# The scale of a weight row and its reciprocal, made on GpSimd in place of VectorE

### What does this kernel compute?

```python
xn = _layernorm(x, axis=-1)
s = _L0_attn_ref(xn, ...)      # (xn @ Wbr @ Wbs -> butterfly of 8 levels) @ Wcr @ Wcm + D * xn
g = _silu(_L0_ffn_ref(xn, weight, bias))
x = x + s * g

# of _L0_ffn_ref, the weight of 2048 x 2048:
w_max = jnp.clip(jnp.max(jnp.abs(weight), axis=1, keepdims=True), 1e-08, None)
w_scale = w_max / QMAX                                             # QMAX = 127
w_q = jnp.clip(jnp.round(weight / w_scale), QMIN, QMAX).astype(jnp.int8)
```

### Which lines change?

After VectorE's reduce of a weight block, the two small operations that follow (clip and multiply by 1/127; reciprocal) move to GpSimd. The second becomes a power with the exponent -1, read from a new one-column constant, and a new semaphore `g_ws` tells ScalarE when it is there. In GpSimd's queue the scales of blocks 0 and 1 stand ahead of the loop over the loads, that of block n-2 behind the load of block n (and behind the power that stands in the same pass), and the last two behind the loop. The counts of the constants' semaphore go up by one.

```diff
         exn = sb("exn", [128, 2])
+        exm = sb("exm", [128, 1])
...
+        g_ws = sem("g_ws")
...
             def quant(oc):
-                scalar.wait_ge(d_ws, 3 * oc + 3)
+                scalar.wait_ge(g_ws, 2 * oc + 2)
...
             vector.memset(exn[:], -0.5).then_inc(d_cst, 1)
+            vector.memset(exm[:], -1.0).then_inc(d_cst, 1)
...
                 vector.reduce_max(out=wstat[:, oc, 0:1], in_=stg[oc % NS][:], axis=AX.X,
                                   apply_absolute_value=True).then_inc(d_ws, 1)
-                vector.wait_ge(d_ws, 3 * oc + 1)
-                vector.tensor_scalar(out=wstat[:, oc, 1:2], in0=wstat[:, oc, 0:1], scalar1=1e-8,
-                                     scalar2=1.0 / 127.0, op0=ALU.max,
-                                     op1=ALU.mult).then_inc(d_ws, 1)
-                vector.wait_ge(d_ws, 3 * oc + 2)
-                vector.reciprocal(out=wstat[:, oc, 2:3], in_=wstat[:, oc, 1:2]).then_inc(d_ws, 1)
...
-            gpsimd.wait_ge(d_cst, 7)
+            def wscale(oc):
+                gpsimd.wait_ge(d_ws, oc + 1)
+                gpsimd.tensor_scalar(out=wstat[:, oc, 1:2], in0=wstat[:, oc, 0:1], scalar1=1e-8,
+                                     scalar2=1.0 / 127.0, op0=ALU.max,
+                                     op1=ALU.mult).then_inc(g_ws, 1)
+                gpsimd.wait_ge(g_ws, 2 * oc + 1)
+                gpsimd.tensor_tensor(out=wstat[:, oc, 2:3], in0=wstat[:, oc, 1:2], in1=exm[:],
+                                     op=ALU.pow).then_inc(g_ws, 1)
+
+            gpsimd.wait_ge(d_cst, 8)
+            wscale(0)
+            wscale(1)
             for oc in range(NS, NT):
                 wload(oc)
                 if oc == 5:
                     power(0)
                 if oc == 9:
                     power(1)
+                wscale(oc - 2)
+            wscale(NT - 2)
+            wscale(NT - 1)
```

More of the change, by code:

```diff
@@ L258, in _ @@
             evict(5, wsm[:], ffnps[0:64, 512:576])
-            scalar.wait_ge(d_cst, 7)
+            scalar.wait_ge(d_cst, 8)
             for oc in range(NT):
@@ L303, in _ @@
                                         op=ALU.is_equal).then_inc(d_cst, 1)
-            vector.wait_ge(d_cst, 5)
+            vector.wait_ge(d_cst, 6)
             vector.tensor_copy(out=ident16[:], in_=ident[:]).then_inc(d_cst, 1)
@@ L462, in _ @@
             tensor.wait_ge(ab_ld, 16)
-            tensor.wait_ge(d_cst, 7)
+            tensor.wait_ge(d_cst, 8)
             tensor.matmul(ffnps[0:64, 0:32], ones32[0:1, 0:64], abuf[:],
```

### What did one profiled run look like?

One profiled execution on the slowest core, in us unless ns is written; L12 is line 12 of the kernel. 1 busy time (PEld: TensorE's weight loads), 2 busy tenths in 40 slices (PEclk: granted clock), 3 DMA queues, 4 the chain that ended last, 5 costly groups with the idle time before them and its releaser, 6 DMA issues.

```text
span 613.9 us, 8642 instructions; the slowest of 8 cores (610.8 to 613.9 us)
## 1 busy us (share of the span) xinstructions
PE 538.2 (88%) x3008; PEld 262.0 (43%) x3008; DVE 489.9 (80%) x539; ACT 376.9 (61%) x336; POOL 62.6 (10%) x88
## 2 busy tenths in 40 slices
PE   0227385599999999999999999999999999999995
PEld 0026253444444444444444444444444444444442
DVE  0578897678888888888888888888888888888855
ACT  0277766866666666666666666666666666666621
POOL 3011110001111111111111111111111111111100
PEclk9999677689999999999999999999999999999999
DMA  8838496236565565566567566565566566543414
GB/s 250 238 137 219 154 289 230 69 78 141 173 176 167 175 170 171 172 170 169 173 176 171 167 172 176 167 177 168 175 177 168 170 176 171 171 157 104 104 68 138
DMA packets 81052, 102.41 MB, mean 167 GB/s; under 512 B 70322, under 2 KB 70386, under 8 KB 70898
## 3 DMA queue, kind: packets, MB, share of 16 engines
q1 hardware_dynamic: 71600, 51.39, 35.2%
q0 software_dynamic: 6992, 49.82, 22.1%
q10 hardware_dynamic: 2418, 0.66, 0.5%
HBM read 52.05 MB, written 33.55 MB: 139 GB/s over the span
## 4 chain that ended last, share of the span: by engine, by line
PE 81%; DVE 10%; issue 3%; DMA 3%; ACT 2%; DVEq 0%; ACTq 0%
PE ffnps L530 71%; DVE wstat L331 4%; PE zps L519 4%; DMA wcrS<-Wcr 3%; PE zps L508 3%; PE tps L496 2%; DVE wT L348 1%; DVE stats L353 1%; DVE wq L342 1%; ACT zs L245 1%; DVE y L389 0%; ACT y L292 0%; ACT wq L205 0%; ACT wT L210 0%; DVE wstat L334 0%
## 5 line engine op out<-in xcount | busy, mean ns | idle before, releaser
L530 PE MATMUL ffnps<-wT,xT 128*128 128x512 f16 x2016 | 449.4, 381 | 0.0
L530 PEld LDWEIGHTS ffnps<-wT,xT 128*128 128x128 f16 x2016 | 195.8, 98 | 235.9 <-issue 5.1
L245 ACT ACTIVATE zs<-zps,stats 128x1024 f16<-128x1024 f32 x64 | 67.8, 1110 | 165.5 <-PE zps L519 165.5
L389 DVE SCALAR_TENSOR_TENSOR y<-ffnps,stats,brep 128x1024 f16<-128x1024 f32 x63 | 80.7, 1281 | 15.6 <-PE ffnps L530 15.5
L353 DVE TENSOR_REDUCE stats<-q 128x1 f32<-128x2048 f32 x32 | 72.9, 2278 | 8.9 <-ACT q L223 8.9
L410 DVE TENSOR_TENSOR ub<-zs,ub 128x2048 f32<-128x2048 f16 x31 | 71.1, 2293 | 3.6 <-DVE zs L407 0.5
L223 ACT ACTIVATE q<-ub,stats 128x2048 f32<-128x2048 f32 x32 | 64.1, 2004 | 3.0
L230 ACT ACTIVATE xn<-v,stats 128x2048 f16<-128x2048 f16 x32 | 63.6, 1987 | 0.0
L220 ACT ACTIVATE q<-ub 128x2048 f32<-128x2048 f32 x32 | 61.0, 1906 | 0.1
L496 PE MATMUL tps<-ident,wq 128*128 128x128 f16 x256 | 27.2, 292 | 37.4 <-DVE wq L342 37.1
L251 ACT ACTIVATE y<-y 128x2048 f16<-128x2048 f16 x31 | 59.1, 1908 | 0.0
(11 more groups left out here) (70 smaller groups left out, 228.4 us busy)
## 6 DMA issues: line engine op xcount, KB each, us to landing
ub<-u SPq DMA_DIRECT2D x32, 1024.0 KB, 7.9
out<-ub POOLq DMA_DIRECT2D x31, 1024.0 KB, 4.2
stg<-Wff POOLq DMA_DIRECT2D x16, 1024.0 KB, 7.0
wbrS<-Wbr ACTq DMA_DIRECT2D x1, 512.0 KB, 26.8
wcm<-Wcm POOLq DMA_DIRECT2D x2, 256.0 KB, 17.5
xT<-v SPq DMA_TRANSPOSE x32, 4.8
out<-ub SPq DMA_DIRECT2D x1, 512.0 KB, 3.6
out<-ub SPq DMA_DIRECT2D x2, 256.0 KB, 3.1
```

The lines of the kernel that those rows point to most:

```text
L245: scalar.activation(out=zs[:, c % 2, h * 1024:(h + 1) * 1024], in_=zps[:, h * 1024:(h + 1) * 1024], func=ACT.Identity, scale=st(c, XS)).th ...
L389: vector.scalar_tensor_tensor(out=y16[:, c % 2, h * 1024:(h + 1) * 1024], in0=ffnps[:, h * 1024:(h + 1) * 1024], scalar=st(c, XS), in1=bre ...
L530: mm = tensor.matmul(ffnps[:, og * 512:(og + 1) * 512], xT[:, c % NX, t, :], wT[:, t, og * 512:(og + 1) * 512], start=(t == 0), stop=(t == ...
```

### How long did it take before?

| what | value |
|---|---|
| time, median of 3 runs (lowest to highest) | 616.18 us (615.75 to 618.18) |
| the profiled execution: its time, and the span of its slowest core | 615.55 us, 613.9 us |
| spans of the 8 cores | 610.8 to 613.9 us |
| TensorE matmul busy | 538.2 us, 88% |
| VectorE busy | 489.9 us, 80% |
| ScalarE busy | 376.9 us, 61% |
| GpSimd busy | 62.6 us, 10% |
| first and last reduce of a weight block start at | 29.3 us, 108.9 us |
| chain that ended last: TensorE, VectorE | 81%, 10% of the span |
| reduce of a weight block, in that chain | 4% of the span |

### Did it help?

The kernel needs nearly the same time, 0.43% more.

The kernel after takes 618.43 us in the median of 12 executions, where the kernel before takes 615.64 us in 12: a ratio of 1.0043, 95% interval 1.0033 to 1.0052, or 2.6 us more. (In two of the 12 executions of after the cores of one die were slowed and the kernel took 720 us; every ratio here leaves such executions out.) The profiled execution took 619.24 us, its slowest core 617.7 us.

A forecast was written before the change was run, and what follows sets the result against it. The prediction took weight preparation ahead of the FFN matmuls as the bound. Terms +1.1 (first block), +2.6 (powers), +1.1 (last block), -1.8 (shorter VectorE cycle) and +1 (write-back waits) summed to about +4 us: 620.0 us, range 616.8 to 623.8.

The forecast's parts named there:

- The longer way to the quantizer: After a block's reduce the scale crosses to GpSimd and back, so the quantizer starts 1.6 to 2.1 us after it, before 0.68.
- VectorE's relief: On VectorE, reduce's end to next write-back goes from 0.47 to about 0.1 us, saving up to 0.37 us a block.
- A delay in the preparation reaches the end undiminished: In weight preparation ahead of the FFN matmuls: TensorE is busy almost throughout behind it, so a delay should reach the end.
- The quantizer starts 0.9 to 1.4 us later: ScalarE's quantizer after each reduce: starts 1.6 to 2.1 us after it instead of 0.68, through the hop to GpSimd.
- The first block delays the row moments by 1.1 us: At the first weight block, ahead of the first row moments: the later quantizer adds 1.1 us.
- The two powers stand behind a scale and cost 1.3 us each: At the two first rows, the power queues on GpSimd behind a later-reduced block's scale: 1.3 us, twice, +2.6.
- The last block costs 1.1 us: At the last weight block of the preparation: the longer way through GpSimd adds 1.1 us.
- The shorter VectorE cycle gives back 1.8 us: Between first and last block: about 0.3 us back in some six blocks (-1.8); write-backs waiting for the quantizer take +1.
- The way to the other side: GpSimd makes both operations in under 0.8 us, VectorE's saving wins, kernel near 615.0 us; faster by over 0.5%: 6%.

### Why the forecast had the direction right and a part of the mechanism missing

The main cause of the loss is GpSimd's queue. GpSimd takes its instructions in order, and the scale of a block, put between its weight loads and its powers, makes both wait until VectorE has reduced that block. With the scales still on GpSimd, but the two powers and five weight loads moved ahead of them, the kernel took 615.02 us, 0.9991 of the kernel before (0.9982 to 1.0000). With the change as it stands it is 1.0043. And with GpSimd doing the same work at the same places in its queue, while VectorE kept its own operations and nobody waited for GpSimd's, it was 1.0058 (1.0046 to 1.0070). The order in the queue thus accounts for all of the loss. The longer way to the quantizer and VectorE's relief about cancel: the kernel without either is at 1.0058, the one with both at 1.0043, and their intervals overlap, so the relief is at most slightly the larger.

The forecast was 620.0 us, 3.8 us more than the 616.18 us it started from, in a range of 616.8 to 623.8. Measured were 618.43 us, inside the range and 2.8 us over the median of the kernel before. It gave 62% to a loss of over 0.5%; the loss was 0.43%, so the outcome it held likeliest did not occur, and the one it gave 32%, within 0.5%, did. Taken by its terms, on the slowest cores of the two profiled executions, from the first reduce to the first product of the recurrent part (89.1 us before, 92.0 after, so +2.9):

- *A delay in the preparation reaches the end undiminished.* Right: behind that product the spans are 495.5 and 495.7 us.
- *The quantizer starts 0.9 to 1.4 us later.* Nearly right, at its lower end: it starts 1.3 us after the reduce at the first block and 1.6 to 1.7 us at the others looked at, where it was 0.6 to 0.7. The first operation on GpSimd takes 0.23 to 0.65 us, the power 0.56 to 1.0.
- *The first block delays the row moments by 1.1 us.* Too large: 0.6 us.
- *The two powers stand behind a scale and cost 1.3 us each.* Right: VectorE waited 1.63 us for each, and from the reduce in front to the next it took 6.87 us where it had been 5.72, so 1.15 us each. (The forecast read 1.6 us from the end of that reduce to the power's use in the kernel before; it is 1.7 us, 45.05 less 43.31.) Before, then after:

```profile
41.02 2.29 DVE L331 TENSOR_REDUCE wstat<-stg 128x1 f32<-128x2048 f32 x1
...
46.74 2.28 DVE L331 TENSOR_REDUCE wstat<-stg 128x1 f32<-128x2048 f32 x1
```

```profile
42.35 2.29 DVE L334 TENSOR_REDUCE wstat<-stg 128x1 f32<-128x2048 f32 x1
...
49.22 2.28 DVE L334 TENSOR_REDUCE wstat<-stg 128x1 f32<-128x2048 f32 x1
```

- *The last block costs 1.1 us.* Right: from the last reduce to the recurrent product it is 10.49 us where it was 9.50.
- *The shorter VectorE cycle gives back 1.8 us, 0.3 us in each of six blocks, and waits for the quantizer take 1 us of that again, so 0.8 us net.* Too small by 1.2 us. Seven steps from one reduce to the next gave back 2.0 us net (8.03 to 7.36 us, 8.02 to 7.36 and 12.04 to 11.33). The waits came about as forecast, 0.35 us at four of the seven steps, 1.4 us in all. But a step without such a wait became 0.5 us shorter (3.46 to 3.53 us where it was 4.01), because VectorE's 0.47 us behind a reduce went altogether.
- *What was missing: the weight loads.* The forecast put the powers behind the scales, but not the loads, which stand in the same queue; a late load was no term of its sum. The load of block 10 went out at 78.17 us, when its buffer had been free since 73.58 (71.49 + 2.09, the quantizer of block 6). VectorE then waited 5.1 us for two blocks, and TensorE behind it:

```profile
78.17 0.61 POOL L589 DMA_DIRECT2D stg<-Wff  x1
...
91.93 2.29 DVE L334 TENSOR_REDUCE wstat<-stg 128x1 f32<-128x2048 f32 x1 [3.89 <-DMA stg<-Wff]
...
96.70 2.29 DVE L334 TENSOR_REDUCE wstat<-stg 128x1 f32<-128x2048 f32 x1 [1.23 <-DMA stg<-Wff]
...
100.02 1.51 PE L493 MATMUL tps<-ident,wq 128*128 128x128 f16 x16 [2.53 <-DVE wq L339]
```

This is the timeline of after: the reduce of block 10 waits 3.89 us for a load issued 13.8 us earlier, and the transposes on TensorE wait 2.53 us for that block's write-back. From the start of the first feed-forward half (the first 32 feed-forward matmuls, which TensorE runs within the preparation) to the reduce of block 12 it took 11.3 us where it had been 10.3, so +1.0. The 5.1 us of waits cost no more, in part because the kernel before had VectorE wait there too, 3.09 us for transposes on TensorE that stand behind the first feed-forward half:

```profile
96.25 0.69 DVE L348 COPY wT<-tps 128x1024 f16<-128x1024 f16 x1 [3.09 <-PE tps L496]
```

With the loads of input tiles 2 and 3 held back these two waits went, blocks 13 to 15 waited in their place, and the kernel took 618.77 us, as the change did.

The sum of the measured terms is 0.6 + 2.3 + 1.0 - 2.0 + 1.0 = +2.9. That the forecast total of about +4 came near is in part luck: its costs were 0.9 us too high and its gain 1.2 us too low, and that stood in for the 1.0 us of the loads that it did not see. How much late loads can weigh shows in the kernel in which the powers alone were moved ahead: VectorE, now faster, waited 8.85 us for one block, and the kernel took 622.02 us, ratio 1.0089. With five loads moved ahead as well it was 0.9991.

The way to the other side that the forecast named, both operations in under 0.8 us, did not occur: from the first one's start to the power's end it is 1.0 to 1.4 us. Their length was not what cost the time anyway: with loads and powers ahead of them the same operations cost the kernel nothing.

The Trainium skill says in "PSUM — Partial Sum Buffer", section "Engine vs sequencer instructions", that the queues of ScalarE, VectorE and GpSimd are strictly first in, first out. The trace agrees: the load of block 10 goes out directly behind the scale in front of it, 4.6 us after its buffer came free.

### What carries over to other kernels?

An engine with little work is not free to take more if it also issues loads: each wait put into its queue holds back every transfer and every small result behind it. So before moving an operation, write down what stands behind it in the new queue, when its inputs are ready and when those behind it could have started, and put transfers whose buffers are free, and results that others wait for, ahead of it. When one such delay is mended and the time gets worse, look for a second in the same queue before giving up the idea.

### What did the runs show of the hardware?

The durations of the small operations on GpSimd go with what VectorE does at the time. On the slowest core of after the first one (128x1) takes 0.23 to 0.25 us where VectorE reduces 32-bit data or rests, and 0.58 to 0.65 us where it overlaps VectorE's 16-bit write-back; the power of one column takes 0.56 us, and 0.98 us where the write-back starts just ahead of it. One place in after where both happen, in its timeline:

```profile
80.38 0.23 POOL L615 TENSOR_SCALAR wstat<-wstat 128x1 f32<-128x1 f32 x1 [1.60 <-DVE wstat L334]
80.56 0.75 DVE L339 TENSOR_SCALAR wq<-wq,wstat 128x2048 f16<-128x2048 f16 x1 [0.35 <-ACT wq L207]
80.75 0.99 POOL L619 TENSOR_TENSOR wstat<-wstat,exm 128x1 f32<-128x1 f32 x1
```

The Trainium skill states in "GPSIMD Engine Reference", section "Specifications", that GpSimd shares its SBUF interfaces with VectorE and contends with some of its instructions; these durations agree, though no run here shows the port itself.

Late loads can cost more than the delay of any one of them. Two kernels, both with the powers ahead, differ only in where five loads stand in GpSimd's queue (that of block 9 goes out 4 to 5 us later in one). One waits 10.6 us for loads on its slowest core and the other 4.1 us, and they are 6 us apart (622.02 and 615.02 us, 0.98% by the ratios). In the slower one a DMA transpose issued 1.3 us behind the load of block 9 took 11.5 to 23.4 us to land; in the faster one, where it follows that load by 5.4 us, it took 6.3 to 8.2 us.

Within one execution the cores fall into two groups in the preparation. In the kernel before, cores 3, 5 and 6 started their eighth reduce 40.6 us after the first, the other five 42.2 us. What goes with it is TensorE's time for the 16 transposes of the fourth block: 1.05 us on the three early cores, 1.86 us on the five late ones. On core 5, then on core 7:

```profile
55.30 1.05 PE L496 MATMUL tps<-ident,wq 128*128 128x128 f16 x16 [1.29 <-DVE wq L342]
```

```profile
54.61 1.86 PE L496 MATMUL tps<-ident,wq 128*128 128x128 f16 x16 [1.29 <-DVE wq L342]
```

The granted clock from 44 to 58 us does not tell the groups apart: it is 0.50 (1.2 GHz) on the late cores 0, 4 and 7, but 1.00 (2.4 GHz) on the late cores 1 and 2, and 0.94 to 1.00 on the early ones. That is 1.6 us without any difference in the program, so single cores of two kernels are to be compared with care. The two cores whose terms are compared above both had the slow transposes.
